# Two attention blocks on a 16x16 grid: depthwise taps by array quarters, spare projection rows, and a residual moved from TensorE to VectorE

### What does this kernel compute?

```python
# block 0
q, k, v = heads(group_norm(x) @ w_qkv.T + b_qkv)
q = layer_norm(dwconv3x3(q, w_pool_q)); k = ...; v = ...   # per head, 9 taps
attn = softmax(q * scale @ k.T + rel_h(q) + rel_w(q))
x = x + (attn @ v + q) @ w_proj.T + b_proj
# block 1: no convolution, a low-rank (LoRA) addition to the q and v weights
q, k, v = heads(group_norm(x) @ (qkv_w + lora) + qkv_b)
attn = softmax(q * scale @ k.T + rel_h(q) + rel_w(q))
x = x + (attn @ v) @ proj_w + proj_b
```

### What does the change do?

- The taps of A and C: each tap is two matmuls of 64 rows by 64 columns. The row half picks the half of the channels, and even and odd taps go to different column halves, so four quarters of the array are used. The diagonals are not centred. ScalarE copies the two banks of partial sums, and two further matmuls (`centre_halves`) add even and odd taps and centre them.
- ScalarE makes the q tap matrices and VectorE those of v, 64 columns wide instead of 128.
- Tile D is projected ahead of C; pieces of its taps, the LoRA product and several waits move. The centring of B no longer waits for the copy of the LoRA product.
- The q rows of the last heads are copied by DMA into unused rows of `q_res`, with their projection weights in unused rows of `w_proj`. `q_project` and its weights are gone.
- In block 0 `add_input` is gone. VectorE adds x and the bias to y in one operation for each half and writes the stream to SBUF; ScalarE's two copies are gone.
- In the last stage of block 0 the sums and the weighing of the last group stand ahead of most projections.

```diff
-            for k in range(TAPS):
-                dve.tensor_scalar(taps_m[:, 0, k, :], centre, vec[:, TAP0 + 9 * A + k:TAP0 + 9 * A + k + 1], None,
-                                  ALU.mult).then_inc(qtaps_set, 1)
+                dve.tensor_scalar(taps_m[:, 1, k, :], ident_stack, vec[:, TAP0 + 9 * C + k:TAP0 + 9 * C + k + 1], None,
+                                  ALU.mult).then_inc(vtaps_set, 1)
...
-                    mm = pe.matmul(cen_ps[t][0:r, :], taps_m[:, v, k, 0:r],
-                                   pad[:, t, k // 3:k // 3 + SIDE, k % 3:k % 3 + SIDE],
-                                   start=(k == 0), stop=(k == TAPS - 1))
-                    if k == TAPS - 1:
-                        mm.then_inc(centred, 1)
+                    out = PARITY[k % 2]
+                    for r, rows in enumerate(PARITY):
+                        mm = pe.matmul(acc_ps[t][r][out, 0:TOK], taps_m[rows, v, k, :],
+                                       pad[rows, t, k // 3:k // 3 + SIDE, k % 3:k % 3 + SIDE],
+                                       start=(k < 2), stop=(k >= TAPS - 2), skip_group_check=True)
+                        if k == TAPS - 1:
+                            mm.then_inc(convolved, 1)
...
+            def halves(t):
+                for r in range(2):
+                    act.wait_ge(convolved, 2 * (A, C).index(t) + r + 1)
+                    act.activation(conv_q[:, r, :], acc_ps[t][r][:, 0:TOK], ACT.Copy).then_inc(halves_out, 1)
...
+            def centre_halves(t):
+                for r, rows in enumerate(PARITY):
+                    pe.wait_ge(halves_out, 2 * (A, C).index(t) + r + 1)
+                    mm = pe.matmul(cen_ps[t][rows], centre_stack, conv_q[:, r, :], start=True, stop=True)
+                mm.then_inc(centred, 1)
...
 centre_tile, t == B:
                     pe.wait_ge(conv_step[0], TAPS)
-                    pe.wait_ge(lora_c, 1)
+                    pe.wait_ge(padded, n_padded[D])
 centre_tile, t == D:
-                    pe.wait_ge(full_set, n_cen[B])
+                    pe.wait_ge(w1_set, 1)
...
 VectorE, block 0:
-            taps(B, 0, TAPS)
-            normalise(A)
             ... (ident_r and nhot_r)
+            taps(B, 0, TAPS)
+            taps(D, 0, 2)
+            normalise(A)
+            taps(D, 2, 3)
             low(A)
-            taps(D, 0, 3)
...
 VectorE, group norm of block 1:
                         dve.wait_ge(y_done[0], t + 1)
+                        dve.scalar_tensor_tensor(out=stream(1, t), in0=y_ps[t], scalar=vec[0:HALF, YB0 + t:YB0 + t + 1],
+                                                 in1=stream(0, t), op0=ALU.add, op1=ALU.add).then_inc(x_set, 1)
+                        dve.wait_ge(x_set, t + 1)
                     dve.bn_stats(stats[:, t, :], stream(b, t)).then_inc(gn_stat[b], 1)
...
 ScalarE, between the blocks:
-            for t in range(2):
-                act.wait_ge(gn_stat[1], t + 1)
-                act.activation(xs[1][0:HALF, t, :], y_ps[t], ACT.Copy).then_inc(x_set, 1)
...
 SyncE:
+            sp.wait_ge(full_set, n_cen[D])
+            for n in range(8):
+                first = 32 * (n % 4) + HD + 1
+                sp.dma_start(q_res[first:first + 8, n // 4, :], full[8 * n:8 * n + 8, D, :]).then_inc(q_own, 16)
...
 last_stage:
-                add_input(b, 1)
+                if b == 1:
+                    add_input(1)
...
-                if b == 0:
-                    q_project(1)
                 pair_by_key(b, g, 1)
...
                 out_project(b, 0, 1)
-                if b == 0:
-                    q_project(0)
-                    add_input(0, 0)
-                out_project(b, 0, 0)
+                if b == 1:
+                    out_project(b, 0, 0)
                 direct_sums(b, g)
                 weigh(b, g)
-                out_project(b, 1, 0)
-                out_project(b, 1, 1)
-                out_project(b, 2, 0)
+                if b == 0:
+                    out_project(b, 0, 0)
+                    out_project(b, 1, 0)
+                    out_project(b, 2, 0)
+                    out_project(b, 1, 1)
+                else:
+                    out_project(b, 1, 0)
+                    out_project(b, 1, 1)
+                    out_project(b, 2, 0)
                 out_project(b, 2, 1)
...
 order of TensorE's first block:
-            convolve(A, 0, 0, TAPS)
-            lora_first()
-            variance(A)
-            project(0, 2, C, w0)
-            project(0, 3, D, w0)
-            centre_tile(B)
+            convolve(A, 0, 0, ROUNDS)
+            project(0, 2, D, w0)
+            centre_halves(A)
+            project(0, 3, C, w0)
+            variance(A)
+            centre_tile(B)
+            lora_first()
             project(0, 4, E, w0)
             variance(B)
...
-            first_stage(0, {0: lambda: convolve(C, 1, 0, 2), 1: c_first, 2: lambda: centre_tile(D)})
-            stage(0, 1, {0: lambda: variance(D), 1: lambda: convolve(C, 1, 4, 6), 3: lambda: convolve(C, 1, 6, TAPS), 4: q_and_c})
+            first_stage(0, {0: lambda: convolve(C, 1, 0, 2), 1: d_and_c, 2: c_and_d})
+            stage(0, 1, {1: lambda: centre_halves(C), 3: q_and_c, 4: ring_and_warm})
```

More of the change, by code:

```diff
@@ L60 @@
 ID0, CEN0, AVG0, SUM0 = 0, 128, 256, 384
-NCST = SUM0 + 128
+STACK0, STACKC0 = SUM0 + 128, SUM0 + 192
+NCST = STACKC0 + 64
+ROUNDS = (TAPS + 1) // 2
 TAP0 = 0
@@ L66 @@
 GRP0 = 65
-NVEC = GRP0 + HALF
+YB0 = GRP0 + HALF
+NVEC = YB0 + 2
 def q_place(h):
@@ L112, in attention_blocks @@
         rel_w = sb("rel_w", [128, 4, SIDE, 32], F32R)
-        lo_w = sb("lo_w", [16, 2 * DIM + 32])
-        add_w = sb("add_w", [HALF + 1, 2, 2, HALF])
-        lo_t = sb("lo_t", [16, 2, DIM])
+        lo_w = sb("lo_w", [64, 2 * DIM + 64])
+        add_w = sb("add_w", [HALF + 1, 2, HALF])
+        lo_t = sb("lo_t", [64, DIM])
         vb1 = sb("vb1", [128, DIM])
         wp = sb("wp", [128, 2, HG, DIM])
-        wpq = sb("wpq", [64, DIM])
-        taps_m = sb("taps_m", [128, 2, TAPS, 128])
+        taps_m = sb("taps_m", [128, 2, TAPS, 64])
         pick = sb("pick", [128, 4, 8, 64], F32R)
@@ L168, in attention_blocks @@
         qkv1_ps = [bank[i][:, 0:TOK] for i in (0, 3, 2)]
-        cen_ps = {t: bank[i][:, 0:TOK] for t, i in ((A, 0), (B, 5), (D, 5), (C, 7), (E, 7))}
+        cen_ps = {t: bank[i][:, 0:TOK] for t, i in ((A, 0), (B, 2), (D, 5), (C, 7), (E, 7))}
+        acc_ps = {A: (bank[6], bank[7]), C: (bank[7], bank[3])}
         var_ps = {t: bank[i][:, c:c + TOK] for t, i, c in ((A, 1, 0), (B, 1, 0), (D, 5, TOK), (C, 7, TOK), (E, 7, TOK))}
@@ L274, in unit_rel_src @@
             return ring_bank(g, r)[0:32, :].rearrange("p (n j) -> p j n", j=2)
-        lora_ps = [bank[i][0:HALF, 0:2 * DIM].rearrange("p (t n) -> p t n", t=2) for i in (3, 5)]
+        lora_ps = [bank[i][0:HALF, 0:2 * DIM].rearrange("p (t n) -> p t n", t=2) for i in (5, 5)]
         block = ctx.enter_context(nc.Block())
@@ L287, in _ @@
             sp.dma_start(vb1[:], v_bias1).then_inc(d_vb, 16)
[L288 to L293, removed]
+            sp.dma_start(add_w[HALF:HALF + 1].rearrange("p t n -> p (t n)"), biases).then_inc(d_bias, 16)
             sp.wait_ge(lo_set[0], 2)
@@ L300, in _ @@
                                  part[16 * i:16 * i + 32, place3[t], :].bitcast(F32)).then_inc(k_rows, 16)
+            sp.wait_ge(full_set, n_cen[A])
+            sp.wait_ge(mx_zeroed, 3)
+            for h in range(8):
+                sp.dma_start(q_res[32 * (h % 4):32 * (h % 4) + HD, h // 4, :], full[HD * h:HD * h + HD, A, :]).then_inc(q_own, 16)
+            sp.wait_ge(full_set, n_cen[D])
+            for n in range(8):
+                first = 32 * (n % 4) + HD + 1
+                sp.dma_start(q_res[first:first + 8, n // 4, :], full[8 * n:8 * n + 8, D, :]).then_inc(q_own, 16)
             for q in range(QT):
@@ L473, in last_stage @@
                 exponentials(b, 4 * (HG - 1) + 2)
+                exponentials(b, 4 * (HG - 1) + 3)
                 if b == 0:
                     v_to_tokens_e()
-                exponentials(b, 4 * (HG - 1) + 3)
                 group_tail(b, HG - 2)
@@ L481, in copy_lora, with set_picks @@
                 act.wait_ge(lora_t, 1)
-                act.activation(lo_t[:], bank[5][0:16, 0:2 * DIM].rearrange("p (k n) -> p k n", k=2), ACT.Copy).then_inc(lora_c, 1)
-            def set_picks():
+                act.activation(lo_t[:], bank[5][0:64, 0:DIM], ACT.Copy).then_inc(lora_c, 1)
+            def set_picks(*versions):
                 act.wait_ge(zeroed, 2)
-                act.wait_ge(d_cst, 16)
                 idv = ident.rearrange("p (i c) -> p i c", i=8)
-                for v, copies in ((0, (0, 1)), (1, (2, 3)), (2, (0, 2)), (3, (1, 3))):
+                for v, copies in versions:
                     for k in copies:
@@ L499, in pad_tile, with q_tap_matrices @@
                                bias=vec[0:r, BQKV0 + t:BQKV0 + t + 1]).then_inc(padded, 1)
[L501 to L505, removed]
+            def q_tap_matrices():
```

(124 more changed lines are left out.)

55 lines of the change are left out of this document (22 added, 33 removed).

### Where does the old version spend its time?

One profiled execution on the slowest core, in us unless ns is written; L12 is line 12 of the kernel. 1 busy time (PEld: TensorE's weight loads), 2 busy tenths in 40 slices (PEclk: granted clock), 3 DMA queues, 4 the chain that ended last, 5 costly groups with the idle time before them and its releaser, 6 DMA issues.

```text
span 93.1 us, 2469 instructions
## 1 busy us (share of the span) xinstructions
PE 86.3 (93%) x1007; PEld 60.6 (65%) x1007; DVE 55.1 (59%) x117; ACT 51.3 (55%) x120; POOL 32.5 (35%) x45
## 2 busy tenths in 40 slices
PE   5989999999999999979999999999897899999980
PEld 2257885477779777846566565598776796858550
DVE  4339999586878695689006315740598695660130
ACT  5010697966705947841978433144926646686730
POOL 7966770099899999990000000000000000000000
PEclk9999999999999999999999999999999999999999
DMA  2999700001111000000000000000000000000002
GB/s 26 326 289 304 137 0 0 0 26 30 33 45 52 4 0 0 7 0 0 0 7 0 0 0 0 0 0 7 0 0 7 0 0 7 0 0 7 0 0 85
DMA packets 2892, 3.26 MB, mean 35 GB/s; under 512 B 625, under 2 KB 2434, under 8 KB 2882
## 3 DMA queue, kind: packets, MB, share of 16 engines
q1 hardware_dynamic: 2050, 1.84, 7.3%
q10 hardware_dynamic: 688, 1.14, 4.2%
q0 software_dynamic: 144, 0.13, 1.0%
HBM read 2.52 MB, written 0.20 MB: 29 GB/s over the span
## 4 chain that ended last, share of the span: by engine, by line
PE 69%; ACT 11%; DVE 11%; DMA 3%; issue 3%
PE bank L813 8%; PE bank L925 7%; PE bank L802 7%; PE bank L958 7%; PE bank L984 5%; PE bank L972 5%; DVE r L625 4%; PE bank L785 3%; PE bank L900 3%; DMA x<-x_t 3%; PE bank L904 3%; ACT pt L422 3%; PE bank L822 3%; DVE mx L632 3%; ACT r L412 3%
## 5 line engine op out<-in xcount | busy, mean ns | idle before, releaser
L632 DVE TENSOR_REDUCE mx<-bank 128x2 fp32r<-128x512 f32 x24 | 15.0, 683 | 3.4 <-PE bank L925 3.4
L422 ACT ACTIVATE pt<-bank 128x512 f32<-128x512 f32 x24 | 13.1, 596 | 4.6 <-PE bank L958 4.6
L625 DVE TENSOR_TENSOR r<-bank,r 32x512 fp32r<-32x512 f32 x12 | 8.2, 682 | 5.1 <-ACT r L412 4.8
L354 POOL TENSOR_SCALAR tap_p<-pad,vec 64x256 f32<-64x256 f32 (+1 forms) x11 | 10.5, 953 | 0.0
L785 PE MATMUL bank<-warm 128*128 128x512 bf16 x25 | 9.3, 510 | 1.0 <-POOL warm L308 1.0
L412 ACT ACTIVATE r<-bank 32x512 fp32r<-32x512 f32 x12 | 7.0, 586 | 4.3 <-PE bank L904 4.2
L802 PE MATMUL bank<-xn,w 96*128 96x256 f32 (+1 forms) x40 | 9.0, 414 | 0.1
L813 PE MATMUL bank<-pad,taps_m 128*128 128x256 f32 x36 | 8.8, 383 | 0.0
L357 POOL TENSOR_TENSOR conv_p<-conv_p,tap_p 64x256 f32<-64x256 f32 (+1 forms) x11 | 8.1, 734 | 0.9
L958 PE MATMUL bank<-q,k 64*128 64x256 f32 x48 | 8.2, 322 | 0.1
L802 PEld LDWEIGHTS bank<-xn,w 96*128 96x128 f32 (+1 forms) x40 | 5.8, 180 | 3.0 <-issue 1.0
(11 more groups left out here) (113 smaller groups left out, 168.2 us busy)
## 6 DMA issues: line engine op xcount, KB each, us to landing
wp<-w_proj ACTq DMA_DIRECT2D x1, 576.0 KB, 7.9
w<-w_qkv SPq DMA_DIRECT2D x1, 432.0 KB, 8.2
w<-w_qkv SPq DMA_DIRECT2D x1, 288.0 KB, 4.6
cst<-consts ACTq DMA_DIRECT2D x1, 256.0 KB, 4.9
x<-x_t SPq DMA_DIRECT2D x1, 192.0 KB, 3.0
out_t<-rows_out SPq DMA_DIRECT2D x2, 96.0 KB, 1.7
w<-w_qkv SPq DMA_DIRECT2D x1, 144.0 KB, 4.8
nhot<-neg_hot ACTq DMA_DIRECT2D x1, 128.0 KB, 5.2
```

Of the source, the lines that this page charges most:

```text
L354: pool.tensor_scalar(tap.rearrange("p (a c) -> p a c", a=SIDE), src, w, None, ALU.mult).then_inc(p_tap, 1)
L422: act.activation(pt[:, h, :, :], key_banks[h][:, :].rearrange("p (k n) -> p k n", k=QT), ACT.Exp, scale=HD ** -0.5).then_inc(exped[b], 1)
L625: dve.tensor_tensor(unit_rel_dst(g, r, 1), unit_rel_src(g, r), unit_rel_dst(g, r, 0).bitcast(F32), ALU.subtract).then_inc(rel_l[b], 1)
L632: dve.tensor_reduce(mx[:, h // 4, :, 64 * (h % 2) + h % 4 // 2], ring_bank(h // 4, 2 + h % 4)[:, :].rearrange("p (q n) -> p q n", q=QT), A ...
```

### How fast was the old version?

| | us |
|---|---|
| median of 3 runs | 95.86 |
| lowest and highest | 95.59, 95.99 |
| the profiled execution's own time | 95.34 |
| its span | 93.1 |
| TensorE busy | 86.3 (93% of the span) |
| VectorE busy | 55.1 (59%) |
| ScalarE busy | 51.3 (55%) |
| GpSimd busy | 32.5 (35%) |

### What was predicted before the run?

In the first block TensorE is nearly gapless, but its work waits for a chain through ScalarE and VectorE. Gains of 1.0 (v), 1.9 (k) and 1.0 (tail) sum to 3.9 us off 95.86: 91.9 us, range 90.3 to 94.0.

### Faster or slower?

Change in run time: -3.5%.

| | before | changed |
|---|---|---|
| median, us | 95.72 (4 runs, 95.34 to 95.99) | 93.93 (4 runs, 92.36 to 98.52) |
| ratio | 1 | 0.965, 95% interval 0.959 to 0.971 |
| the profiled execution's own time, span | 95.34, 93.1 | 92.36, 90.1 |
| TensorE, VectorE, ScalarE busy | 86.3, 55.1, 51.3 | 80.2, 55.8, 51.4 |

The ratio and the trace are of executions in which TensorE's granted clock stayed at 1.0 (92.36 and 92.37 us here); the median also holds two in which it fell, at 95.48 and 98.52 us. The change makes the kernel faster, by 3.3 us in that comparison; the spans of the two traces differ by 3.0.

The account below looks back on a forecast made before the run.

Parts of the forecast that it names:

- Four quarters run together, 2.4 us for eighteen matmuls: Tap matmuls: 4.5 rounds of four, each costing what four column strips cost, 0.53 us, together 2.4 us.
- q gains nothing: The q tile's taps: two ScalarE copies (about 0.4 us each) and a centring (about 0.5) give back what quarters save.
- v gains 1.0 us: The v tile's taps, on TensorE while their product is not yet awaited: 3.9 - 2.4 - 0.5 = 1.0 us off.
- The k tile gains 1.9 us: Front: dropping the wait before its centring and narrower tap matrices start keys and relative positions earlier, 1.9 us.
- The end gains 1.0 us: Tail of block 0: 1.3 us from removed matmuls, less 0.53 for a fused addition, plus 0.2 from SBUF reads; net 1.0.
- The sum: Whole kernel: 1.0 (v) + 1.9 (k) + 1.0 (tail) = 3.9 us off 95.86, giving 91.9 us.
- the matmuls that go earn only 1.3 us: Tail: without query projection and input addition, 2.0 us less matmul work but 1.3 gained, as the last exponential ends near 51.5.
- one of 0.53: Tail: VectorE's new fused addition for the second half comes on the path, costing 0.53 us.
- The 0.2 us for a normalisation that reads SBUF: Tail: reading the sum from SBUF in the normalisation gives back 0.2 us.
- The other side: Taps: quarters do not run together, 7.8 us a tile instead of 3.9, time near 99.7 us; chance of slower 0.07.

Follow-up runs that it names:

- filling the pause: The changed kernel with seven warm-up matmuls between the variance of A and the centring of B: 92.77 us median, ratio 0.987 to the kernel before.

### Why was the prediction right in direction and size, and wrong in some of its parts?

**The main cause.** The kernel is faster because less stands between the last exponentials of block 0 and the statistics of block 1, on TensorE and on ScalarE. From the centring of tile E to the group sums the kernel before takes 12.77 us, the changed one 11.41, and the kernel before with the end's part of the change alone 11.40; to block 1's first projection it is 14.95, 13.45 and 13.45. This 1.5 us is there in every pair of traces. The rest of the measured gain is in the front, 1.41 us between the two traces, and most of it is not work saved: 1.12 us is the loss that the kernel before has when its first matmuls run at half pace. With the full pace from the start, the unchanged kernel reaches the centring of E at 43.69 us instead of 44.81, and the changed one at 43.40. The changed kernel loses little by a slow start (43.53 in such a trace), since VectorE, not TensorE, holds its head: TensorE waits for the k taps in either case, 1.47 us or 0.72. The times fit that. With the end's part alone the two executions at a granted clock of 1.0 took 92.50 and 93.99 us, with the whole change 92.36 to 92.50.

**"Four quarters run together, 2.4 us for eighteen matmuls": right.** They took 2.38, read ahead of time from four column strips that ran side by side. This agrees with the Trainium skill, "TensorEngine Tiling (Array Packing)", section Key Properties, by which different tiles can load weights and multiply in parallel.

**"q gains nothing": right, but for a slow start.** With q's taps as full matmuls again two executions at the full clock took 92.06 and 92.35 us, no more than the changed kernel. With a slow start the centring of E came about 0.3 us later.

**"v gains 1.0 us": right, but the new order took 0.6 of it.** From the centring of the k tile to that of E the changed kernel takes 26.55 us, and 27.60 with the taps of both tiles full again: 1.05 us, all of it v's, as with q's taps alone full it is 26.44. The kernel before takes 27.01 there, so with full taps the new order would be 0.6 us slower than the old one. The first LoRA product (0.52 us), which stood ahead of the k tile's centring, now stands behind it; that this is the reason is read from the rows and not tested by itself.

**"The k tile gains 1.9 us": this step failed.** The 1.9 rested on three things. First, the centring of the k tile was taken to wait for the copy of the LoRA product, from the end of its taps at 16.26 to 17.69. But TensorE had projections to do until 17.66, and of the dropped wait it stood idle for 0.17 us only. Second, the narrower tap matrices were to free VectorE, but nine of 64 columns took 3.45 us and nine of 128 had taken 3.71. One of 64 columns takes 0.24 us; three of them stretched to 2.0 to 2.3 us, side by side, between 8.2 and 10.5 us, while GpSimd issued a DMA and cleared buffers (8.07 to 10.4), and in the kernel before it was much the same. And two casts had moved ahead of the k taps: these began at 11.90 us instead of 11.66. Third, keys and relative positions were to follow. The centring of the k tile did begin earlier, at 16.85 instead of 17.83, but against the unchanged kernel with a quick start (16.68) it is no gain at all. LoRA products were put behind it and two taps of tile D ahead of q's normalisation (18.06 instead of 16.76), so of the 0.98 us the k tile's normalisation kept 0.51 (20.62 instead of 21.13), and the first relative positions began at 22.07 us, later than before (21.63), not 1.9 earlier. Undoing both orders gave them back 1.0 us, and the centring of E only 0.2 to 0.3: they were not the limit either. What the front gains shows further on, where the v tile is ready earlier. Before, its normalisation held up VectorE ahead of the third group's relative positions, and the scores of that group began at 41.14 us; now at 39.72.

**"The end gains 1.0 us": too low, by two errors of opposite sign.** The sum let the matmuls that go earn only 1.3 us, because the last exponential stood at 51.5. But it moved too. Counted from the centring of E, it now ends 5.48 us later instead of 6.65: some of the matmuls had stood ahead of the exponentials, and a copy on ScalarE that stood between the third and the last had waited for TensorE (the four took 2.79 us from first to last, and now 2.06). So the direct sums begin 5.54 us behind the centring of E instead of 8.02, 2.48 less. Against that, both of VectorE's fused additions (0.48 and 0.45 us) are on the path, where the sum had one of 0.53: from the first half's y to the group sums it is 2.43 us instead of 1.32. The 0.2 us for a normalisation that reads SBUF came nearly as forecast: its two operations take 0.73 us instead of 0.99, and 0.14 of it shows at the first projection. With TensorE adding the input again, the way from the centring of E to that projection was 13.80 us: moving the residual earned 0.35, the spare rows and the order of the last stage 1.15. How these two share it was not tested.

**The sum.** 3.9 us was forecast; 3.0 is between the spans and 3.3 between the times. Between the traces the parts are 0.98 up to the k tile's centring (forecast 1.9), 0.43 from there to the centring of E (forecast 1.0), and 1.59 in and behind the end (forecast 1.0). That the time fell into the range is luck in part: the 0.98 came from something that the sum did not hold, the slow start of the trace that was read, to which the changed kernel is insensitive. Against the unchanged kernel's quicker executions (94.13 to 94.47 us) the changed one (92.36 to 92.50) gains 1.9 us. The step that was missing was to ask whether the first rows of the trace are always so: five equal warm-up matmuls at 0.46 us each, where the same matmuls later in the same kernel take 0.25, said that TensorE had not yet reached its pace.

**The other side** (quarters one after the other, 99.7 us) did not occur. Its price was too low: two tiles at 3.9 us more are 7.8 us, and with the 2.9 us of the k tile and the end taken off, 95.86 becomes 100.8 us, before the copies and the centring of the halves are counted.

### What carries over to other kernels?

When matmuls are taken away, look at what stands behind them in the queue: the "fixed" exponential that seems to cap the gain moves along. A head start on one tile earns nothing if the same engine has the same total to do before the next wait; follow it to the next two marks before adding it to a sum. A wait that the chain shows is worth only the time in which the engine had nothing else queued: here 0.17 us and not 1.4. And before a baseline trace is believed, compare equal instructions within it and read a second trace: here 1.1 of the 1.4 us gained in the front was the slow start of the one that was read.

### What did the runs show of the hardware?

- TensorE's first matmuls run at one of two paces at the same granted clock of 1.00 (2.4 GHz): the five warm-up matmuls take 1.24 us in one trace of the kernel before and 2.29 in another, and the first projections 1.97 and 2.76. The column of the granted clock does not show it, the durations do. The Trainium skill, "TensorE: Matmul & The Clock Gate", Part 1, says that the array starts at 1.2 GHz and reaches 2.4 GHz after sustained work, at a point that varies from run to run; the two durations agree with that.
- The granted clock also falls later, from 1.0 to 0.50 (1.2 GHz). In the trace with the input added by TensorE, TensorE was busy for 0.54 of the 3 us before it:

```profile
14.00:17.00 3.00, 0.54 (x4) 0.14 (x2) 2.86 (x6) 1.32 (x3) 2.92 (x4) 1.00 0.00 0
17.00:20.00 3.00, 3.00 (x11) 1.21 (x11) 2.58 (x6) 1.12 (x3) 2.83 (x4) 0.68 0.03 5
20.00:24.00 4.00, 4.00 (x14) 2.56 (x18) 1.40 (x3) 1.39 (x4) 1.73 (x3) 0.50 0.00 0
24.00:28.00 4.00, 4.00 (x82) 2.85 (x79) 1.75 (x3) 1.17 (x3) 3.79 (x5) 0.50 0.07 17
```

The columns are the stretch, its length, busy us of TensorE, its weight loads, VectorE, ScalarE and GpSimd, the granted clock, and DMA. Of the changed kernel's eight executions five had a mean below 0.99, of 44 of the kernel before two. But the end's change alone, without the pause in the front, had two in four, and filling the pause left two in six. In the trace with q's taps full the clock fell at 58 us, behind 6 us in which TensorE was busy for 5.47. What makes it fall more often stays open.
- Halving the width of VectorE's tap matrices shortened each, but hardly the nine together: 3.71 us for nine of 128x128, 3.45 for nine of 128x64 (ScalarE made nine of 128x64 in 2.26). The lines of the two kernels, with the shortest, the median and the longest in ns:

```profile
L671 DVE TENSOR_SCALAR taps_m<-cst,vec x9: 272/495/1733, 7.5 to 10.9; 128x128 f32<-128x128 f32 x9
L685 DVE TENSOR_SCALAR taps_m<-cst,vec x9: 240/244/2289, 7.7 to 10.9; 128x64 f32<-128x64 f32 x9
```

Some stand still for about 2 us, in the same stretch in both kernels, in which GpSimd issues a DMA (from 8.07 us in the changed one) and runs its memsets (until 10.4). That GpSimd's work causes this is not tested. As VectorE paces the changed kernel's head, these 2 us lie on its path.
